# Adding the self-loop weight: four products with a diagonal matrix, or four VectorE instructions on the transposed blocks

## The chip, the cores and the metric

The kernel runs on one core of a Trainium2 chip. The metric is the device time of one execution in microseconds (us). The engines are called PE (TensorE), DVE (VectorE), ACT (ScalarE), POOL (GpSimd) and SP (SyncE). ACT and SP also issue the transfers from memory, each on a queue of its own.

## The reference, cut to what matters

Four graph layers run one after the other over the same dense matrix `adj` of 4096 x 4096 floats and node features `x` of 4096 x 128 floats. Only the first layer has a self-loop weight `beta`:

```python
# layer 0 (DEGREE)
inv_deg = 1.0 / (jnp.sum(adj, axis=1) + beta)
agg = adj @ x + beta[:, None] * x
x = layernorm(x + inv_deg[:, None] * agg @ kernel + bias)
# layer 1 (CONCAT): relu([x, adj @ x] @ W.T + b), residual, layernorm
# layer 2 (BATCHNORM): adj @ (x @ W) + b, batch norm, leaky relu, residual, layernorm
# layer 3 (SAGE): x @ W_self + (adj @ x / clip(deg, 1)) @ W_neigh, residual, layernorm
```

Everything is in float32, and `adj` (64 MB) is read four times.

## The kernel before, in words

A layer is cut into 8 chunks of 512 rows of `adj`. A chunk arrives as two slabs of 4 MB, each with half of the columns, in a ring `raw` of three slabs. Each slab is loaded in four parts: parts 0 and 1 by SP, parts 2 and 3 by ACT (`load_slab`). A slab's place is free (`free_slab`) once DVE has transposed its 8 pairs of blocks and, in the first layer, POOL has also folded it.

DVE's `turn` transposes one pair of 128-column blocks at a time into a ring `turned` of 8 pairs; 16 pairs, n = 0 to 15, make a chunk. PE's `multiply` takes the pair and adds two products to `agg`, a PSUM tile with a half for every second chunk. A float32 product is two PE instructions, so a pair is 4 instructions and a chunk 64. The order on every engine is written out by hand.

In the first layer the row sums of `adj` are also needed. POOL folds each slab in four pieces (`fold_slab`, L249), the halves of its rows added onto each other, and ACT sums each piece by 4 activations (`sum_rows`, L314). Four pieces are in flight, so a fold of the next slab waits until ACT has summed the piece before it in the same buffer. PE's `degrees` (L718) and the product with the weights (L739) for chunk c stand behind pair 1 of chunk c + 1 (`WEIGHTS_AT`). They wait for all 8 sums of chunk c. DVE's epilogue of chunk c stands behind pairs 10, 11, 12 and 14 of chunk c + 1.

The self-loop weight is added as follows. The 32 rows of `beta` and the weights `w1` are loaded, PE turns them in `place` (behind pair 3 of the first chunk), and ACT copies the result to `loop_rows` (L406) and `w1_t` (L408). POOL's `make_diagonal` (L258) builds four 128 x 128 matrices with `beta` on the diagonal for each chunk. PE's `add_loops` (L681) multiplies them with the chunk's own rows of `x`, 8 PE instructions, behind pair 12 (`OWN_AT`).

ACT's own order at the start is: the loads of `x` for chunks 0 to 7, with those of `beta`, `w1`, slab 1 and the constants between them; `load(2)`; `load(3)`; `sum_rows(0, 0)`; the copies L406 and L408; `load(4)`; `sum_rows(0, 1)`.

Of the kernel before, what the change touches and what calls it, by code (L numbers as in the profile page):

```python
# [11 lines left out]
CHUNKS = NODES // CHUNK  # L12
# [20 lines left out]
EPILOGUE_AT = (10, 11, 12, 14)  # L33


def pair_blocks(k, n):

    t, i = divmod(n, SLAB_PAIRS)
    if k == 0 and t == 0:
        piece, two = divmod(i, 2)  # L40
        return t, [(P * piece + QUAD * s, BLOCK_SET * s + piece) for s in (2 * two, 2 * two + 1)]
    s, h = divmod(i, 2)
    return t, [(P * b + QUAD * s, BLOCK_SET * (BLOCK_SET * t + s) + b) for b in (2 * h, 2 * h + 1)]


def gnn_layers(nc, x, adj, w_degree, bias_degree, self_loop, w_concat, bias_concat, w_batch, bias_batch,
# [9 lines left out]
    with ExitStack() as ctx:  # L56
        def sbuf(name, shape, dtype=f32):
            return ctx.enter_context(nc.sbuf_tensor(name, shape, dtype))

        def psum(name, shape):  # L60
            return ctx.enter_context(nc.psum_tensor(name, shape, f32))

        def sem(name):
            return ctx.enter_context(nc.semaphore(name))
# [16 lines left out]
        new = sbuf("new", [P, 2, BLOCK_SET, FEATURES])  # L81
        biased = sbuf("biased", [P, BLOCK_SET, FEATURES])
        own_rows = sbuf("own_rows", [P, BLOCK_SET, FEATURES])
        diagonal = sbuf("diagonal", [P, BLOCK_SET, P])
        normed_t = sbuf("normed_t", [P, 2, CHUNK])
        w1 = normed_t[:, 0, 0:2 * FEATURES]
        loops_raw = normed_t[0:BLOCKS, 1, 0:P]
# [41 lines left out]
        own_turned = psum("own_turned", [P, CHUNK])  # L129
        rows_turned = psum("rows_turned", [P, 2, CHUNK])  # L130
        sums = psum("sums", [P, CHUNK])
        y_rows = y[:, :].rearrange("p (b d) -> p b d", b=BLOCK_SET)
        y_own_rows = y_own[:, :].rearrange("p (b d) -> p b d", b=BLOCK_SET)

# [12 lines left out]
        def lanes(q):  # L147
            return slice(QUAD * q, QUAD * (q + 1))

        def columns(b):  # L150
            return slice(P * b, P * (b + 1))
# [8 lines left out]
        loops_turned, loops_placed = sem("loops_turned"), sem("loops_placed")  # L160
        w1_turned, w1_placed, self_made = sem("w1_turned"), sem("w1_placed"), sem("self_made")
        rows_folded, rows_summed = sem("rows_folded"), sem("rows_summed")
        diagonal_made, loops_added, biased_made = sem("diagonal_made"), sem("loops_added"), sem("biased_made")
        degree_done, degree_copied, inverse_ready = sem("degree_done"), sem("degree_copied"), sem("inverse_ready")
        agg_copied, y_done, y_read = sem("agg_copied"), sem("y_done"), sem("y_read")
        own_flipped, own_copied = sem("own_flipped"), sem("own_copied")
# [24 lines left out]
        def load_slab(engine, i, quadrants):  # L191
            k, t = divmod(i, SLABS)
            a, s = divmod(k % CHUNKS, BLOCK_SET)
            for q in quadrants:
                engine.dma_start(raw[lanes(q), i % RAW_RING, :, :], adj_slabs[a, s, t, q],  # L195
                                 ).then_inc(slab_loaded[i % RAW_RING], 16)

        def wait_slab(engine, i):
# [6 lines left out]
        @block.sync  # L205
        def _(sp):
            def store(c):
                sp.wait_ge(x_normed, CHUNKS * SAGE + c + 1)
                a, s = divmod(c, BLOCK_SET)
                for q in range(QUADRANTS):  # L210
                    sp.dma_start(out_by_chunk[a, s, q], even[lanes(q), chunk_blocks(c), :]).then_inc(stored, 16)

            for piece in range(PIECES):
                for q in (0, 2, 1, 3):
                    sp.dma_start(raw[lanes(q), 0, :, columns(piece)], adj_slabs[0, 0, 0, q][:, :, columns(piece)],
                                 ).then_inc(piece_loaded[piece], 16)
            for i in range(1, SLAB_COUNT):
                if i >= RAW_RING:
                    free_slab(sp, i)
                load_slab(sp, i, (0, 1))  # L220
                if i % SLABS == 0 and i >= SLABS * (CHUNKS * SAGE + 3):
                    store(i // SLABS - CHUNKS * SAGE - 3)
            for c in range(CHUNKS - 3, CHUNKS):
                store(c)
            sp.wait_ge(stored, LOAD * CHUNKS)

        @block.gpsimd
        def _(pool):
# [20 lines left out]
                    nc.gpsimd.tensor_tensor(folds[:, f], raw[:, i % RAW_RING, groups, 0:HALF],  # L249
                                            raw[:, i % RAW_RING, groups, HALF:WIDTH], ALU.add).then_inc(rows_folded, 1)  # L250

            def make_diagonal(c):
                if c == 0:
                    pool.wait_ge(loops_placed, 1)
                else:
                    pool.wait_ge(loops_added, c)
                for b in range(BLOCK_SET):
                    made = nc.gpsimd.tensor_scalar(diagonal[:, b, :], ident[:, :],  # L258
                                                   loop_rows[:, BLOCK_SET * c + b:BLOCK_SET * c + b + 1], None, ALU.mult)
                made.then_inc(diagonal_made, 1)  # L260

            def make_biased(c):
                pool.wait_ge(x_loaded[c], LOAD)
                if c == 0:
# [5 lines left out]
                                        ALU.add).then_inc(biased_made, 1)  # L270

            fold_slab(0)
            make_diagonal(0)
            make_biased(0)
            fold_slab(1)
            for c in range(1, CHUNKS):
                fold_slab(SLABS * c)
                make_diagonal(c)
                fold_slab(SLABS * c + 1)
                make_biased(c)  # L280
            nc.gpsimd.tensor_tensor(w3_self[:, :], w3_self[:, :], ident[:, :], ALU.add).then_inc(self_made, 1)
# [2 lines left out]
        def _(act):  # L284
# [107 lines left out]
                        free_slab(act, i)  # L392
                    load_slab(act, i, (2, 3))

            for c in range(CHUNKS):
                load_x(c)
                if c == 0:
                    load_loops()
                if c == 3:
                    load(1)  # L400
                    load_constants()
            load(2)
            load(3)
            sum_rows(0, 0)
            act.wait_ge(loops_turned, 1)
            nc.scalar.activation(loop_rows[:, :], sums[:, 0:BLOCKS], ACT.Copy).then_inc(loops_placed, 1)  # L406
            act.wait_ge(w1_turned, 1)
            nc.scalar.activation(w1_t[:, :, :], own_turned[:, 0:2 * FEATURES].rearrange("p (a b) -> p a b", a=2),  # L408
                                 ACT.Copy).then_inc(w1_placed, 1)
            load(4)  # L410
            sum_rows(0, 1)

# [65 lines left out]
        def _(dve):  # L478
# [8 lines left out]
            def turn(layer, c, n):  # L487
                k = CHUNKS * layer + c
                p = PAIRS * k + n
                t, ((f, _), (g, _)) = pair_blocks(k, n)  # L490
                i = SLABS * k + t
                if i == 0:
                    if n % 2 == 0:
                        dve.wait_ge(piece_loaded[n // 2], LOAD)
                elif n % SLAB_PAIRS == 0:
                    wait_slab(dve, i)
                if p >= TURNED_RING:
                    dve.wait_ge(pair_used, p - TURNED_RING + 1)
                held = raw[:, i % RAW_RING, :, :]
                if g - f == QUAD:  # L500
                    squares = held[:, :, f:f + 2 * QUAD].rearrange("p g (b j) -> p g b j", b=2)
                else:
                    squares = held.rearrange("p g (b v) -> p g b v", b=BLOCK_SET)[
                        :, :, f // P:f // P + 2, f % P:f % P + QUAD]
                nc.vector.transpose(turned[:, p % TURNED_RING].rearrange("p b (g r) -> p g b r", g=GROUPS), squares,  # L505
                                    ).then_inc(pair_turned, 1)

            def invert(c):
                dve.wait_ge(degree_copied, c + 1)
# [135 lines left out]
        def _(pe):  # L645
# [23 lines left out]
            def place():  # L669
                pe.wait_ge(loops_loaded, LOOPS)  # L670
                pe.wait_ge(ident_made, 1)
                nc.tensor.transpose(sums[:, 0:BLOCKS], loops_raw, ident[0:BLOCKS, 0:BLOCKS]).then_inc(loops_turned, 1)
                for a in range(2):
                    last = nc.tensor.transpose(own_turned[:, columns(a)], w1[:, columns(a)], ident[:, :])
                last.then_inc(w1_turned, 1)

            def add_loops(c):
                into = agg[:, c % 2, :].rearrange("p (q b j) -> p b q j", q=QUADRANTS, b=BLOCK_SET)
                pe.wait_ge(diagonal_made, c + 1)
                for b in range(BLOCK_SET):  # L680
                    last = nc.tensor.matmul(into[:, b], even[:, BLOCK_SET * c + b, :],  # L681
                                            diagonal[:, b, :].rearrange("p (q j) -> p q j", q=QUADRANTS),
                                            start=False, stop=False)
                last.then_inc(loops_added, 1)

            def flip_own(layer, c):
                n = own_count(layer, c)
# [78 lines left out]
            def chunk(layer, c, last_layer, last_c):  # L766
                for n in range(PAIRS):
                    multiply(layer, c, n)
                    if layer == DEGREE and c == 0 and n == 3:
                        place()  # L770
                    if last_c is not None and n == WEIGHTS_AT:
                        weights(last_layer, last_c)
                    if last_layer == CONCAT and n == 10:
                        flip_output(last_c)
                    if n == OWN_AT:
                        if layer == DEGREE:
                            add_loops(c)
                        elif layer != BATCHNORM:
                            flip_own(layer, c)
                    if last_layer == CONCAT and n == 12:  # L780
                        project(last_c)
                    if layer == SAGE and n == 14:
                        own_products(c)
# [41 lines left out]
```

## Time and profile before

| | |
|---|---|
| time, median of 3 runs | 1053.46 us (1050.64 to 1054.96) |
| the profiled execution: its time, its span | 1054.2 us, 1052.4 us |
| busy: PE, DVE, ACT, POOL | 92%, 72%, 21%, 17% of the span |
| DMA | 273.70 MB, 260 GB/s on the mean |
| granted TensorE clock, mean | 0.973 of full speed |

Busy shares are means over stages with different limits: the start, four layers and the crossing from the third layer to the fourth. The kernel before is best read stage by stage, from the chain of work that ended last.

### The profile page before, as it was taken

The numbers are of one execution on the slowest core, as the hardware profiler recorded it, in microseconds if no ns is written. First come the engines' busy times: TensorE is split into PE (matmuls) and PEld (weight loads), VectorE is DVE, ScalarE is ACT, GpSimd is POOL, SyncE is SP. The second block draws the span as 40 slices with busy tenths as digits, with TensorE's granted clock in tenths as the row PEclk, the third lists the DMA queues.
The fourth block names the chain that finished last, engine by engine and source line by source line (L and its number), as shares of the span: only waits on it lengthen the run. The fifth ranks groups of instructions, "written<-read, shape, count | busy, mean of one in ns | idle before, by whom it ended". The sixth has DMA issues, their size and how long they took to land.

```text
span 1052.4 us, 8140 instructions
## 1 busy us (share of the span) xinstructions
PE 967.1 (92%) x2659; PEld 462.1 (44%) x2659; DVE 756.1 (72%) x1107; ACT 220.1 (21%) x789; POOL 180.4 (17%) x116
## 2 busy tenths in 40 slices
PE   1646999999999999999999999999957899999996
PEld 0213444444444454555454444444423444444443
DVE  2134998888888777766777777777777977777771
ACT  0022655456541111111111000000014211011102
POOL 1308767787620000000000000000000000000000
PEclk9876999999999999999999999999988999999999
DMA  9999989999899888898888999999991499999900
GB/s 194 223 230 238 296 260 301 276 312 279 267 295 311 289 262 268 275 284 260 265 281 257 304 305 303 305 308 312 311 302 34 145 360 310 287 278 302 285 11 20
DMA packets 152362, 273.70 MB, mean 260 GB/s; under 512 B 6017, under 2 KB 23297, under 8 KB 152321
## 3 DMA queue, kind: packets, MB, share of 16 engines
q1 hardware_dynamic: 79584, 138.42, 44.7%
q10 hardware_dynamic: 72736, 134.77, 41.2%
q8 instruction: 21, 0.34, 0.1%
q14 instruction: 21, 0.16, 0.0%
HBM read 271.07 MB, written 2.10 MB: 260 GB/s over the span
## 4 chain that ended last, share of the span: by engine, by line
PE 85%; ACTq 5%; DVE 5%; DMA 3%; ACT 2%; issue 1%; DVEq 0%
PE agg L665 79%; DMA raw<-in_adj 3%; ACTq L288 3%; PE y L739 2%; DVE turned L505 2%; ACTq L293 1%; PE y_own L706 1%; PE y_own L755 1%; PE y L737 1%; DVE stats L550 1%; PE own_turned L694 1%; ACT projected L314 1%; PE agg L681 1%; ACTq L305 1%; ACTq L195 1%
## 5 line engine op out<-in xcount | busy, mean ns | idle before, releaser
L505 DVE STREAM_TRANSPOSE turned<-raw 128x1024 f32<-128x1024 f32 x512 | 623.8, 1235 | 259.7 <-PE agg L665 192.4
L665 PE MATMUL agg<-turned,odd 128*128 128x512 f32 x1024 | 451.8, 595 | 13.0 <-ACT odd L351 13.0
L665 PEld LDWEIGHTS agg<-turned,odd 128*128 128x128 f32 x1024 | 190.6, 191 | 235.3 <-issue 213.4
L665 PE MATMUL agg<-turned,even 128*128 128x512 f32 x512 | 234.1, 615 | 35.3 <-DMA even<-in_x 28.7
L665 PE MATMUL agg<-turned,projected 128*128 128x512 f32 x512 | 220.4, 592 | 0.0
L665 PEld LDWEIGHTS agg<-turned,even 128*128 128x128 f32 x512 | 99.6, 199 | 157.6 <-issue 143.6
L249 POOL TENSOR_TENSOR projected<-raw 128x1024 f32<-128x1024 f32 x64 | 149.0, 2365 | 86.8 <-ACT projected L314 49.1
L665 PEld LDWEIGHTS agg<-turned,projected 128*128 128x128 f32 x512 | 97.0, 190 | 121.0 <-issue 121.0
L314 ACT ACTIVATE projected<-projected 128x256 f32<-128x256 f32 x256 | 102.4, 402 | 17.2 <-DVE turned L505 13.7
L345 ACT ACTIVATE std<-var_eps 128x4 f32<-128x4 f32 x32 | 6.6, 206 | 235.2 <-DVE var_eps L557 235.1
L314 ACT ACTIVATION_READ_ACCUMULATOR projected<-projected 128x1 f32 x256 | 47.9, 187 | 0.0
L332 ACT ACTIVATE odd<-agg 128x512 f32<-128x512 f32 x8 | 4.8, 597 | 194.9 <-DVE bn_stats L525 194.9
L351 ACT ACTIVATE even<-new,minus_mean,rstd 128x128 f32<-128x128 f32 x64 | 26.4, 482 | 44.7 <-DVE minus_mean L572 44.7
L351 ACT ACTIVATE odd<-new,minus_mean,rstd 128x128 f32<-128x128 f32 x64 | 26.4, 482 | 41.4 <-DVE minus_mean L572 41.4
L550 DVE BATCH_NORM_STATS2 stats<-new 128x6 f32<-128x128 f32 x128 | 26.9, 272 | 0.3
L361 ACT ACTIVATE own_t<-own_turned 128x512 f32<-128x512 f32 x16 | 9.6, 597 | 77.6 <-PE own_turned L694 76.0
L339 ACT ACTIVATE agg_t<-agg 128x512 f32<-128x512 f32 x24 | 14.3, 596 | 52.2 <-PE agg L665 52.2
L258 POOL TENSOR_SCALAR diagonal<-ident,loop_rows 128x128 f32<-128x128 f32 x32 | 18.8, 613 | 28.8 <-ACT loop_rows L406 28.8
L681 PE MATMUL agg<-diagonal,even 128*128 128x128 f32 x64 | 9.5, 296 | 14.1 <-POOL diagonal L258 14.1
L543 DVE SCALAR_TENSOR_TENSOR new<-y,inv_degree,own_rows 128x128 f32<-128x128 f32 x32 | 8.7, 335 | 15.3 <-PE y L739 15.3
L681 PEld LDWEIGHTS agg<-diagonal,even 128*128 128x128 f32 x64 | 9.1, 209 | 18.2 <-POOL diagonal L258 14.9
L314 ACT ACT_TABLE_LOAD x1 | 1.3, 1283 | 71.5 <-issue 71.5
(71 smaller groups left out, 314.1 us busy)
## 6 DMA issues: line engine op xcount, KB each, us to landing
raw<-in_adj ACTq DMA_DIRECT2D x126, 1024.0 KB, 15.2
raw<-in_adj SPq DMA_DIRECT2D x126, 1024.0 KB, 13.9
raw<-in_adj SPq DMA_DIRECT2D x16, 256.0 KB, 9.0
even<-in_x ACTq DMA_DIRECT2D x32, 64.0 KB, 12.8
out<-even SPq DMA_DIRECT2D x32, 64.0 KB, 13.7
normed_t<-in_L_gnn_beta ACTq DMA_DIRECT2D x8, 2.0 KB
normed_t<-in_L_gnn_W ACTq DMA_DIRECT2D x1, 128.0 KB
w<-in_L_gnn_kernel ACTq DMA_DIRECT2D x1, 64.0 KB, 18.0
```

The source lines that it names most:

```text
L195: engine.dma_start(raw[lanes(q), i % RAW_RING, :, :], adj_slabs[a, s, t, q],).then_inc(slab_loaded[i % RAW_RING], 16)
L249: nc.gpsimd.tensor_tensor(folds[:, f], raw[:, i % RAW_RING, groups, 0:HALF], raw[:, i % RAW_RING, groups, HALF:WIDTH], ALU.add).then_inc(r ...
L258: made = nc.gpsimd.tensor_scalar(diagonal[:, b, :], ident[:, :], loop_rows[:, BLOCK_SET * c + b:BLOCK_SET * c + b + 1], None, ALU.mult)
L288: act.dma_start(even[lanes(q), chunk_blocks(c), :], x_by_chunk[a, s, q]).then_inc(x_loaded[c], 16)
L314: done = nc.scalar.activation(folds[:, f, g, :], folds[:, f, g, :], ACT.Copy, accum_out=row_parts[:, c % 2, t, at:at + 1])
L339: nc.scalar.activation(agg_t[:, :].rearrange("p (b q j) -> p b q j", b=BLOCK_SET, q=QUADRANTS), agg[:, e % 2, :].rearrange("p (q b j) -> p ...
L351: done = nc.scalar.activation(output_of(layer)[:, BLOCK_SET * c + b, :], new[:, e % 2, b, :], ACT.Identity, scale=rstd[:, e % 2, b:b + 1], ...
L505: nc.vector.transpose(turned[:, p % TURNED_RING].rearrange("p b (g r) -> p g b r", g=GROUPS), squares,).then_inc(pair_turned, 1)
L550: last = nc.vector.bn_stats(stats[:, e % 2, b, :], new[:, e % 2, b, :])
L665: last = nc.tensor.matmul(agg[:, k % 2, :], operand_of(layer)[:, at, :], turned[:, p % TURNED_RING, b, :], start=n == 0 and b == 0, stop=n ...
L681: last = nc.tensor.matmul(into[:, b], even[:, BLOCK_SET * c + b, :], diagonal[:, b, :].rearrange("p (q j) -> p q j", q=QUADRANTS), start=F ...
L739: last = nc.tensor.matmul(y[:, columns(b)], agg_t[:, columns(b)], by, start=layer != CONCAT, stop=True)
```

## The change: what it does

`beta` is added to `adj`'s own diagonal before the product, so that the matrix product itself gives `adj @ x + beta * x`. The two pairs of chunk c that hold its own columns are n = 2c and n = 2c + 1. Behind each of the two transposes DVE waits for its own result and then runs two SCALAR_TENSOR_TENSOR instructions on the 128 x 128 elements where the rows cross the columns: identity times `beta` plus the block. The identity lies in PSUM, in `rows_turned`, where PE's `place` now puts it by one more transpose. `make_diagonal`, `add_loops` and the tile `diagonal` are gone.

The very first chunk would need `loop_rows` at its first pair. It therefore takes its two slabs in the other order (`slab_part`), so that its own pairs become n = 8 and 9. The loads of `x` go round with it (chunks 4 to 7 first), and ACT makes the copies L406 and L408 ahead of `load(2)`.

```diff
+def slab_part(k, t):
+
+    return SLABS - 1 - t if k == 0 else t
...
             fold_slab(0)
-            make_diagonal(0)
             make_biased(0)
             fold_slab(1)
             for c in range(1, CHUNKS):
                 fold_slab(SLABS * c)
-                make_diagonal(c)
                 fold_slab(SLABS * c + 1)
                 make_biased(c)
...
-            for c in range(CHUNKS):
+            for c in (*range(BLOCK_SET, CHUNKS), *range(BLOCK_SET)):
                 load_x(c)
-                if c == 0:
+                if c == BLOCK_SET:
                     load_loops()
-                if c == 3:
+                if c == CHUNKS - 1:
                     load(1)
                     load_constants()
-            load(2)
-            load(3)
-            sum_rows(0, 0)
             act.wait_ge(loops_turned, 1)
             nc.scalar.activation(loop_rows[:, :], sums[:, 0:BLOCKS], ACT.Copy).then_inc(loops_placed, 1)
             act.wait_ge(w1_turned, 1)
...
+            load(2)
+            load(3)
+            sum_rows(0, 0)
             load(4)
             sum_rows(0, 1)
...
+                done = nc.vector.transpose(turned[:, p % TURNED_RING].rearrange("p b (g r) -> p g b r", g=GROUPS), squares)
+                own = [b for b, at in enumerate((first, second)) if layer == DEGREE and at // BLOCK_SET == c]
+                if own:
+                    step(done)
+                    if c == 0:
+                        dve.wait_ge(ident_placed, 1)
+                        dve.wait_ge(loops_placed, 1)
+                for b in own:
+                    at = (first, second)[b]
+                    crossing = turned[:, p % TURNED_RING, b].rearrange("p (q b r) -> p b q r", q=QUADRANTS, b=BLOCK_SET)[
+                        :, at % BLOCK_SET]
+                    done = nc.vector.scalar_tensor_tensor(out=crossing, in0=placed_ident, scalar=loop_rows[:, at:at + 1],
+                                                          in1=crossing, op0=ALU.mult, op1=ALU.add)
+                done.then_inc(pair_turned, 1)
...
+                nc.tensor.transpose(rows_turned[:, 0, 0:P], ident[:, :], ident[:, :]).then_inc(ident_placed, 1)
                 nc.tensor.transpose(sums[:, 0:BLOCKS], loops_raw, ident[0:BLOCKS, 0:BLOCKS]).then_inc(loops_turned, 1)
...
-            def add_loops(c):
-                into = agg[:, c % 2, :].rearrange("p (q b j) -> p b q j", q=QUADRANTS, b=BLOCK_SET)
-                pe.wait_ge(diagonal_made, c + 1)
-                for b in range(BLOCK_SET):
-                    last = nc.tensor.matmul(into[:, b], even[:, BLOCK_SET * c + b, :],
-                                            diagonal[:, b, :].rearrange("p (q j) -> p q j", q=QUADRANTS),
-                                            start=False, stop=False)
-                last.then_inc(loops_added, 1)
...
                     if n == OWN_AT:
-                        if layer == DEGREE:
-                            add_loops(c)
-                        elif layer != BATCHNORM:
+                        if layer in (CONCAT, SAGE):
                             flip_own(layer, c)
```

Three places show how the instructions move. The first is ACT at the start, from the second batch of `x` on: before, the copies (`loop_rows`, and `w1_t`, which the rows call `w_t`) stand behind the slab loads and the row sums (`projected,row_parts`).

```order
L288 DMA even<-in_x 32x4x128 x16
L195 DMA raw<-in_adj 32x16x512 x4
L314 ACT_TABLE_LOAD
L314 ACTIVATE projected,row_parts<-projected 128x256 x16
L406 ACTIVATE loop_rows<-sums 128x32
L408 ACTIVATE w_t<-own_turned 128x256
L195 DMA raw<-in_adj 32x16x512 x2
```

On ACT after the change, the same place:

```order
L283 DMA even<-in_x 32x4x128 x16
L398 ACT_TABLE_LOAD
L398 ACTIVATE loop_rows<-sums 128x32
L400 ACTIVATE w_t<-own_turned 128x256
L202 DMA raw<-in_adj 32x16x512 x4
L309 ACTIVATE projected,row_parts<-projected 128x256 x16
L202 DMA raw<-in_adj 32x16x512 x2
```

The table load and the two copies moved from behind the four slab loads (and the 16 sums) to ahead of them.

The second place is POOL in the first two chunks. Before, the diagonal matrices stand between the folds (`projected<-raw`) and the sum of `x` and the bias (`biased`):

```order
L249 TENSOR_TENSOR projected<-raw 128x1024 x4
L258 TENSOR_SCALAR diagonal<-ident,loop_rows 128x128 x4
L268 TENSOR_TENSOR biased<-even,bias 128x512
L249 TENSOR_TENSOR projected<-raw 128x1024 x8
L258 TENSOR_SCALAR diagonal<-ident,loop_rows 128x128 x4
L249 TENSOR_TENSOR projected<-raw 128x1024 x4
L268 TENSOR_TENSOR biased<-even,bias 128x512
```

On POOL after the change, the same place and the next chunk:

```order
L256 TENSOR_TENSOR projected<-raw 128x1024 x4
L265 TENSOR_TENSOR biased<-even,bias 128x512
L256 TENSOR_TENSOR projected<-raw 128x1024 x12
L265 TENSOR_TENSOR biased<-even,bias 128x512
L256 TENSOR_TENSOR projected<-raw 128x1024 x8
```

Nothing on POOL's row now needs `loop_rows`, and the fold of slab 1 follows that of slab 0 with only `biased` between.

The third place is DVE, from its first instruction to the first epilogue. Before, 27 transposes stand there in one row; after the change the row is cut four times:

```order
L500 STREAM_TRANSPOSE turned<-raw 128x16x2x32 x9
L511 SCALAR_TENSOR_TENSOR turned<-rows_turned,loop_rows,turned 128x4x32 x2
L500 STREAM_TRANSPOSE turned<-raw 128x16x2x32
L511 SCALAR_TENSOR_TENSOR turned<-rows_turned,loop_rows,turned 128x4x32 x2
L500 STREAM_TRANSPOSE turned<-raw 128x16x2x32 x9
L511 SCALAR_TENSOR_TENSOR turned<-rows_turned,loop_rows,turned 128x4x32 x2
L500 STREAM_TRANSPOSE turned<-raw 128x16x2x32
L511 SCALAR_TENSOR_TENSOR turned<-rows_turned,loop_rows,turned 128x4x32 x2
L500 STREAM_TRANSPOSE turned<-raw 128x16x2x32 x7
```

The first two cuts are pairs 8 and 9 of chunk 0, the next two pairs 2 and 3 of chunk 1. Chunks 5, 6 and 7 have theirs among the pairs behind which the epilogue stands.

## Rows read from the trace of the kernel before

**Rows 1.** The page's first part: busy us (share of span) x instructions.
```profile
PE 967.1 (92%) x2659; PEld 462.1 (44%) x2659; DVE 756.1 (72%) x1107; ACT 220.1 (21%) x789; POOL 180.4 (17%) x116
```

**Rows 2.** Chain that ended last, first layer: start us, us, what.
```profile
54.67 28.77 DMA raw<-in_adj
83.46 9.14 DVE turned L505 x8
...
93.42 6.50 ACT projected L314 x32
...
99.96 1.03 PE sums L718 x4
101.00 1.89 PE y L739 x8
102.89 20.25 PE agg L665 x44
123.14 0.89 PE agg L681 x8
124.03 8.59 PE agg L665 x20
132.61 0.35 PE sums L718 x4
132.96 0.99 PE y L739 x8
133.95 18.89 PE agg L665 x44
```

**Rows 3.** Timeline of the start: start us, us, engine, line, what, [idle before <- releaser].
```profile
33.60 0.24 PE L672 MATMUL sums<-ident,normed_t 32*128 32x32 f32 x1
...
42.66 6.06 PE L665 MATMUL agg<-turned,even 128*128 128x512 f32 x8 [5.01 <-DVE turned L505]
...
53.15 18.35 ACTq L195 DMA_DIRECT2D raw<-in_adj  x4
...
53.66 5.68 PE L665 MATMUL agg<-turned,even 128*128 128x512 f32 x8 [4.94 <-DMA even<-in_x]
...
71.54 1.28 ACT L314 ACT_TABLE_LOAD   x1 [71.54 <-issue]
...
79.22 0.18 ACT L406 ACTIVATE loop_rows<-sums 128x32 f32<-128x32 f32 x1
79.30 0.37 ACT L408 ACTIVATE w_t<-own_turned 128x256 f32<-128x256 f32 x1
79.50 2.35 POOL L258 TENSOR_SCALAR diagonal<-ident,loop_rows 128x128 f32<-128x128 f32 x4 [28.85 <-ACT loop_rows L406]
...
81.90 2.08 PE L681 MATMUL agg<-diagonal,even 128*128 128x128 f32 x8 [14.06 <-POOL diagonal L258]
83.03 9.34 POOL L249 TENSOR_TENSOR projected<-raw 128x1024 f32<-128x1024 f32 x4
...
92.45 0.92 ACTq L195 DMA_DIRECT2D raw<-in_adj  x2
```

**Rows 4.** One stretch: us, busy us of each engine (instructions), granted clock, DMA share, GB/s.
```profile
42.00:47.00 5.00, 4.34 (x5) 1.85 (x6) 1.64 (x2) 0.00 (x0) 5.00 (x3) 0.50 1.11 206
```

**Rows 5.** Six chunks from 132.61 us: sum and mean busy us of each engine.
```profile
sum 178.20, PE 178.20 PEld 86.36 DVE 156.93 ACT 96.60 POOL 123.98; mean PE 29.70 PEld 14.39 DVE 26.16 ACT 16.10 POOL 20.66
```

**Rows 6.** All waits of DVE from 132 to 311 us: total us, times, longest.
```profile
DVE turned L505 <- PE agg L665: 19.9, 26, 1.8
```

**Rows 7.** L543 in the first layer: count, ns min/median/max, first and last start.
```profile
L543 DVE SCALAR_TENSOR_TENSOR new<-y,inv_looped,biased x32: 339/343/352, 107.8 to 316.5; 128x128 f32<-128x128 f32 x32
```

**Rows 8.** A DVE line by form, 120 to 320 us: busy us, mean ns.
```profile
L512 DVE TENSOR_SCALAR clipped<-row_degrees 128x4 f32<-128x4 f32 x7 | 9.1, 1304 | 0.0
```

**Rows 9.** Timelines of DVE and ACT, two epilogues.
```profile
136.88 1.60 DVE L510 TENSOR_TENSOR degree<-row_degrees,loop_rows 128x4 f32<-128x4 f32 x1
138.51 0.18 DVE L511 RECIPROCAL inv_looped<-degree 128x4 f32<-128x4 f32 x1
...
164.55 0.69 ACT L323 ACTIVATE row_degrees<-sums 32x4 f32<-32x4 f32 x4 [5.04 <-DVE turned L505]
```

More of the change, by code:

```diff
@@ L33 @@
 EPILOGUE_AT = (10, 11, 12, 14)
+def slab_part(k, t):
+    return SLABS - 1 - t if k == 0 else t
 def pair_blocks(k, n):
-    t, i = divmod(n, SLAB_PAIRS)
-    if k == 0 and t == 0:
+    t, i = slab_part(k, n // SLAB_PAIRS), n % SLAB_PAIRS
+    if k == 0 and n < SLAB_PAIRS:
         piece, two = divmod(i, 2)
-        return t, [(P * piece + QUAD * s, BLOCK_SET * s + piece) for s in (2 * two, 2 * two + 1)]
+        return t, [(P * piece + QUAD * s, BLOCK_SET * (BLOCK_SET * t + s) + piece) for s in (2 * two, 2 * two + 1)]
     s, h = divmod(i, 2)
@@ L83, in gnn_layers @@
         own_rows = sbuf("own_rows", [P, BLOCK_SET, FEATURES])
-        diagonal = sbuf("diagonal", [P, BLOCK_SET, P])
         normed_t = sbuf("normed_t", [P, 2, CHUNK])
@@ L131, in gnn_layers @@
         sums = psum("sums", [P, CHUNK])
+        placed_ident = rows_turned[:, 0, 0:P].rearrange("p (q j) -> p q j", q=QUADRANTS)
         y_rows = y[:, :].rearrange("p (b d) -> p b d", b=BLOCK_SET)
@@ L162, in gnn_layers @@
         rows_folded, rows_summed = sem("rows_folded"), sem("rows_summed")
-        diagonal_made, loops_added, biased_made = sem("diagonal_made"), sem("loops_added"), sem("biased_made")
+        ident_placed, biased_made = sem("ident_placed"), sem("biased_made")
         degree_done, degree_copied, inverse_ready = sem("degree_done"), sem("degree_copied"), sem("inverse_ready")
@@ L193, in load_slab @@
             a, s = divmod(k % CHUNKS, BLOCK_SET)
+            part = slab_part(k, t)
             for q in quadrants:
-                engine.dma_start(raw[lanes(q), i % RAW_RING, :, :], adj_slabs[a, s, t, q],
+                engine.dma_start(raw[lanes(q), i % RAW_RING, :, :], adj_slabs[a, s, part, q],
                                  ).then_inc(slab_loaded[i % RAW_RING], 16)
@@ L214, in _ @@
                 for q in (0, 2, 1, 3):
-                    sp.dma_start(raw[lanes(q), 0, :, columns(piece)], adj_slabs[0, 0, 0, q][:, :, columns(piece)],
+                    sp.dma_start(raw[lanes(q), 0, :, columns(piece)], adj_slabs[0, 0, slab_part(0, 0), q][:, :, columns(piece)],
                                  ).then_inc(piece_loaded[piece], 16)
@@ L250, in fold_slab @@
                                             raw[:, i % RAW_RING, groups, HALF:WIDTH], ALU.add).then_inc(rows_folded, 1)
-            def make_diagonal(c):
-                if c == 0:
-                    pool.wait_ge(loops_placed, 1)
-                else:
-                    pool.wait_ge(loops_added, c)
-                for b in range(BLOCK_SET):
-                    made = nc.gpsimd.tensor_scalar(diagonal[:, b, :], ident[:, :],
-                                                   loop_rows[:, BLOCK_SET * c + b:BLOCK_SET * c + b + 1], None, ALU.mult)
-                made.then_inc(diagonal_made, 1)
             def make_biased(c):
@@ L393, in load @@
                     load_slab(act, i, (2, 3))
-            for c in range(CHUNKS):
+            for c in (*range(BLOCK_SET, CHUNKS), *range(BLOCK_SET)):
                 load_x(c)
-                if c == 0:
+                if c == BLOCK_SET:
                     load_loops()
-                if c == 3:
+                if c == CHUNKS - 1:
                     load(1)
                     load_constants()
-            load(2)
-            load(3)
-            sum_rows(0, 0)
             act.wait_ge(loops_turned, 1)
@@ L489, in turn @@
                 p = PAIRS * k + n
-                t, ((f, _), (g, _)) = pair_blocks(k, n)
-                i = SLABS * k + t
+                _, ((f, first), (g, second)) = pair_blocks(k, n)
+                i = SLABS * k + n // SLAB_PAIRS
                 if i == 0:
@@ L504, in turn @@
                         :, :, f // P:f // P + 2, f % P:f % P + QUAD]
-                nc.vector.transpose(turned[:, p % TURNED_RING].rearrange("p b (g r) -> p g b r", g=GROUPS), squares,
-                                    ).then_inc(pair_turned, 1)
+                done = nc.vector.transpose(turned[:, p % TURNED_RING].rearrange("p b (g r) -> p g b r", g=GROUPS), squares)
[12 more added lines that the diff above has]
+                done.then_inc(pair_turned, 1)
             def invert(c):
@@ L675, in place @@
                 last.then_inc(w1_turned, 1)
-            def add_loops(c):
-                into = agg[:, c % 2, :].rearrange("p (q b j) -> p b q j", q=QUADRANTS, b=BLOCK_SET)
-                pe.wait_ge(diagonal_made, c + 1)
-                for b in range(BLOCK_SET):
-                    last = nc.tensor.matmul(into[:, b], even[:, BLOCK_SET * c + b, :],
-                                            diagonal[:, b, :].rearrange("p (q j) -> p q j", q=QUADRANTS),
-                                            start=False, stop=False)
-                last.then_inc(loops_added, 1)
             def flip_own(layer, c):
```

## The prediction

> **What bounds the kernel now.** I read the page's busy shares first. PE is busy for 92% of the span [rows 1], so time is won where PE works less, or where it waits. Then I read the chain that ended last, in order of time [rows 2]. From 99.96 us on, the first layer's chain is PE alone: products, 0.89 us of `add_loops` once per chunk, the row-sum products and the weights. Seven chunks (1 to 7) show the 0.89 us. Six chunks in a row take 29.70 us each with PE busy for all of it [rows 5], and DVE waits there for nothing but PE [rows 6]. So in this stretch PE sets the pace, and neither transfers nor DVE do.
>
> Before 99.96 us it is different. The timeline [rows 3] shows two things that PE waits for. Slab 2, issued at 54.67, lands at 83.44 us, and DVE starts on chunk 1 at 83.46 [rows 2]. And the row sums of chunk 0 are complete only at 99.92, when 6.50 us of ACT activations end. Going back from there: ACT had to issue `load(4)` at 92.45, for which POOL had to end its fold (83.03 + 9.34 = 92.37). POOL began that fold late because it had sat 28.85 us in `make_diagonal` waiting for `loop_rows`, which ACT copied at 79.22, behind its slab loads and sums [rows 3]. PE's own wait of 14.06 us for `diagonal` lies ahead of the landing of slab 2 and is for the larger part no loss by itself; the late fold is.
>
> **The change part by part.**
>
> *Products with the diagonal.* 0.89 us of PE in each of chunks 1 to 7 go [rows 2]: 6.2 us. PE being always busy there, all of it lies on the path, if the others keep up (below).
>
> *POOL's order.* The fold of slab 1 now waits only for ACT's first sums. ACT issues the four slab loads `load(2)` and `load(3)` in 18.35 us from 53.15, then sums; the sums start at T. Before, T was 71.54 + 1.28 (table load) = 72.8. Now table load and copies stand ahead of the loads, 1.28 + 0.18 + 0.37 = 1.8 us. PE's `place` was done at 33.6 [rows 3], so ACT doesn't wait for it. Whether the loads end 1.8 us later is not shown. Bounds: not at all (T = 71.5), since 18.35 us for four issues means that ACT is held by a full queue, which a short pause lets drain; or fully (73.4). I take the first, as a held issue row is what the trace has. Then: four activations with their reads, 6.50 / 4 = 1.6, release the fold; 9.34 for the fold; 0.9 + 0.1 for `load(4)`; 6.50 for the last sums. Together T + 18.5 = 90.0 us, where the trace had 99.96.
>
> *Slab 2.* Its landing is the other condition. I keep 83.44, with 1.8 us more as the other bound, since the same transfers of the same sizes run in the same order. DVE needs 9.14 / 8 = 1.1 us for a pair, so PE starts chunk 1 at 84.6. PE will have been idle for several us by then. After 5.01 and 4.94 us of idleness the 8 instructions of two pairs took 6.06 and 5.68 us [rows 3], at a granted clock of 0.50, the 1.2 GHz level, in the first 5 us of the one [rows 4]. At the full level 8 take 8 x 18.89 / 44 = 3.4 us [rows 2]. I take 5.9, so pairs 0 and 1 end at 90.5.
>
> The Trainium skill, "TensorE: Matmul & The Clock Gate", section "What's actually happening", says that the array falls to half its clock when idle and gets the full one back only after it has been busy. It speaks against this change, because the `add_loops` at 81.90 had woken the array just ahead of slab 2; the clock row above agrees. With a warm array the pairs would end at 88.0 and the row sums alone would decide, 0.5 us earlier.
>
> So PE is ready for the weights at 90.5 and the sums at 90.0. Row-sum product and weights take 1.34 us in the steady part (132.61 to 133.95) and took 2.93 in the cold (99.96 to 102.89) [rows 2]; I take 1.5, as PE comes warm and without a pause. Pair 2 of chunk 1 then starts at 92.0 instead of 102.89: 10.9 us. Chunk 1 itself began cold, 20.25 us for 44 instructions against 18.89: another 1.4 us [rows 2].
>
> *The new DVE work.* Per chunk four SCALAR_TENSOR_TENSOR and two waits for its own transpose. The nearest row is L543: the same operation, 128 x 128, one input in PSUM, one in SBUF, 0.339 to 0.352 us over 32 instructions, all while POOL was folding in and out [rows 7]. The wait for an own result costs a gap of 0.03 us (136.88 + 1.60 to 138.51) [rows 9]; for a transpose behind which the next can't start early I take 0.1, and 0.34 as the upper bound. So 4 x 0.343 + 0.2 = 1.6 us per chunk. It hides behind PE: DVE is busy for 26.16 of 29.70 us [rows 5], and comes to 27.7 of the new 29.70 - 0.89 = 28.8. That is 1.1 us of slack where there were 3.5, with a ring of 8 pairs ahead of PE. Without that cover each us over would cost seven. The first chunk's DVE wait for `loop_rows` (now about 54.7) falls in a time when slab 2 is not there, and costs nothing. So do the additional transpose in `place` and POOL's missing 2.35 us per chunk.
>
> *Sum.* 10.9 + 1.4 + 6.2 = 18.5 us. From the profiled execution's 1054.2 that leaves 1035.7. The median lies 0.7 lower, and small stalls, from the slack just named, lie on the other side; I say 1036.
>
> **The rivals.**
>
> *The row-sum loop becomes the bound.* DVE's epilogue, ACT's normalization, its next load, POOL's fold and ACT's `copy_degrees` wait for each other in a ring. From an epilogue's start at 136.88 to the next chunk's copied row sums it took 164.55 + 0.69 - 136.88 = 28.4 us [rows 9], against 28.8 wanted. Where own pairs stand in the epilogue (chunks 5 to 7), 1.6 more make 30.0. Were all six chunks 2 to 7 late by 1.2, 7 us would be lost: 1043. For it: the slack of 0.4. Against: other chunks had less contention, and the ring of 8 pairs absorbs a few us before PE feels it.
>
> *The loads become the bound.* 8.39 MB per chunk in 28.8 us is 291 GB/s, over 282 now. If the transfers could not follow, six times 0.89 would be lost: 1041. Against it: DVE never waits for a slab from 132 to 311 us [rows 6].
>
> *The start is not won.* If slab 2 comes late, by some 8 us as ACT's place in the queues is lost, the 6.2 us and little more remain: about 1046 to 1049. Against it stand the same transfers in nearly the same order.
>
> *Slower: POOL holds the new DVE instructions.* DVE's L512, 128 x 4 elements, took 1.304 us on the mean while POOL was folding [rows 8], so some DVE instructions do wait for POOL's. If each new one waited for a whole piece, 9.34 / 4 = 2.34, DVE would need 26.16 + 4 x 2.34 + 0.2 = 35.7 us per chunk. From 83.46, seven chunks and two pairs then end at about 336, PE's next pair 1.7 later, where PE now stands at 132.61 + 178.20 = 310.8: about 27 slower, 1081. It decides from the point where 83.46 + 7D + 2.3 passes 309.1, D = 31.9, or 1.39 us per new instruction. Against it: L543 shows 0.352 at most.
>
> The Trainium skill, "SBUF — State Buffer", section "SBUF: two separate sides", gives a rule for who is held. GpSimd shares a port pair with VectorE as an exclusive lock, taken by VectorE instructions with two SBUF inputs or in a two-port mode. An instruction with a tensor in PSUM would not be held, and L543 agrees.
>
> **How the numbers follow.** What a measurement of this kernel can tell from no change is about 0.5%, 5 us. The forecast, 1033 to 1040 (the 1.8 us of ACT's pause lies in it), gets 0.62; better than 1033, because the start gains more, 0.04. The loop gets 0.14, the loads 0.08. The start not won gets 0.07, of which 0.04 is within 0.5%. The slower rival gets 0.05, of which 0.01 ends near no change. That makes faster 0.91, same 0.05, slower 0.04. The range 1031 to 1044 leaves out the last two cases.
>
> **What would show it.** In the changed profile: POOL's second fold starts near 73 us and ends near 82.5; the row-sum products stand near 90.5 in place of 99.96; the chain has 27.5 us of products per chunk and no L681; the new DVE instructions take 0.34 us each; DVE's waits for PE shrink but don't vanish. The prediction is wrong if slab 2 lands after 86 us, if PE waits for `turned` or for row sums in chunks 2 to 7, or if the new instructions take over 0.6 us.

## The result and the profile after

The changed kernel takes 1037.01 us, the median of 4 runs (1035.11 to 1039.21), where the kernel before took 1053.39 beside it. The ratio is 0.9848, with a 95% interval of 0.9819 to 0.9877: 16.4 us faster. The profiled execution is the slowest of the four, 1039.21 us with a span of 1037.4. In one experiment below two executions ran at a mean granted clock of 0.66 and 0.84, where all others had 0.97 to 0.99, and took 1493.39 and 1181.33 us; no number below uses them.

The chain that ended last, in order of time, answers to [rows 2]:

```profile
56.58 30.74 DMA raw<-in_adj
...
87.34 1.26 DVE turned L500
...
88.64 5.72 PE agg L672 x8
94.36 0.41 PE sums L717 x4
94.78 1.02 PE y L738 x8
95.79 27.47 PE agg L672 x64
123.26 0.35 PE sums L717 x4
123.61 0.99 PE y L738 x8
124.60 27.47 PE agg L672 x64
```

Pair 2 of chunk 1 starts at 95.79 in place of 102.89, 7.1 us earlier. A chunk then takes 27.47 + 0.35 + 0.99 = 28.81 us, and there is no row of a product with a diagonal any more. Before, the same pair of chunk 2 stood at 133.95; now it stands at 124.60, 9.35 us earlier: 7.1 and the first chunk's 2.25. Six more chunks (2 to 7) add 0.89 each. Together 14.7 us, of the 15.0 by which the two profiled executions differ.

The start, in the timeline (start us, us, what, [idle before <- releaser]), answers to [rows 3]:

```profile
55.15 1.28 ACT L398 ACT_TABLE_LOAD   x1 [55.15 <-issue]
55.24 1.30 ACTq L202 DMA_DIRECT2D raw<-in_adj  x1
...
56.44 0.20 ACT L398 ACTIVATE loop_rows<-sums 128x32 f32<-128x32 f32 x1
...
56.58 18.79 ACTq L202 DMA_DIRECT2D raw<-in_adj  x3
...
75.41 0.42 ACT L309 ACTIVATE projected<-projected 128x256 f32<-128x256 f32 x1 [18.50 <-issue]
...
77.31 9.24 POOL L256 TENSOR_TENSOR projected<-raw 128x1024 f32<-128x1024 f32 x4 [20.45 <-ACT projected L309]
...
86.64 0.91 ACTq L202 DMA_DIRECT2D raw<-in_adj  x2
```

Two things are to be seen. POOL's second fold begins 1.9 us after ACT's first sums, where it stood 10.2 us behind them before (83.03 against 72.8). And everything up to ACT's first slab load runs about 2 us later in this execution than in the one before (55.24 against 53.15), ahead of anything that the copies could delay; the landing of slab 2, 87.31, is 3.9 us later than before.

On DVE, the new instruction, the mean of six chunks from 123.26 us on, and all waits for PE from 80 to 310 us:

```profile
L511 DVE SCALAR_TENSOR_TENSOR turned<-rows_turned,loop_rows,turned x32: 341/348/352, 56.8 to 285.7; 128x128 f32<-128x128 f32 x32
```

```profile
sum 172.84, PE 172.84 PEld 81.00 DVE 163.00 ACT 96.61 POOL 113.58; mean PE 28.81 PEld 13.50 DVE 27.17 ACT 16.10 POOL 18.93
```

```profile
DVE turned L500 <- PE agg L672: 8.5, 8, 1.8
```

0.348 us in the median, for the 0.343 of L543 [rows 7]. DVE's 26.16 us per chunk [rows 5] became 27.17, with PE busy in all of 28.81. Its waits for PE fell from 19.9 us [rows 6] to 8.5, over a longer stretch.

### The profile page after: what moved, and what is told of

Same layout as the page of the kernel before. It is cut to its first block, busy times and chain, and to the rows that moved or that the text cites. A ratio compares the mean times of both kernels' runs of the same rounds, so it can differ in the third digit from the quotient of the medians.

```text
span 1037.4 us, 8016 instructions
## 1 busy us (share of the span) xinstructions
PE 958.7 (92%) x2596; PEld 452.9 (44%) x2596; DVE 763.1 (74%) x1139; ACT 220.3 (21%) x789; POOL 161.8 (16%) x84
## 4 chain that ended last, share of the span: by engine, by line
PE 86%; ACTq 5%; DVE 4%; DMA 3%; ACT 1%; issue 1%; DVEq 0%
PE agg L672 80%; DMA raw<-in_adj 3%; ACTq L283 3%; PE y L738 2%; DVE turned L500 1%; ACTq L288 1%; PE y_own L705 1%; PE y_own L754 1%; PE y L736 1%; DVE stats L557 1%; PE own_turned L693 1%; ACTq L300 1%; ACT normed_t L381 0%; ACTq L202 0%; DVE new L628 0%
## 5 line engine op out<-in xcount | busy, mean ns | idle before, releaser
L570 DVE SCALAR_TENSOR_TENSOR newton<-rstd,var_eps 128x4 f32<-128x4 f32 x32 | 16.3, 509 | 1.1
L318 ACT ACTIVATE row_degrees<-sums 32x4 f32<-32x4 f32 x32 | 5.3, 164 | 39.1 <-DVE turned L500 20.6
L738 PE MATMUL y<-w_t,agg_t 128*128 128x128 f32 x64 | 12.4, 275 | 0.0
```

Source lines behind the costliest of these rows:

```text
L570: step(nc.vector.scalar_tensor_tensor(out=scratch, in0=r, scalar=-0.5, in1=square, op0=ALU.mult, op1=ALU.mult))
L738: last = nc.tensor.matmul(y[:, columns(b)], agg_t[:, columns(b)], by, start=layer != CONCAT, stop=True)
```

## The experiments

Runs that were made together share the runs of the kernel before; their times are medians of 4 executions.

**One part alone: the copies early, the products kept.** In the kernel before, only ACT's order was changed.

```diff
-            load(2)
-            load(3)
-            sum_rows(0, 0)
             act.wait_ge(loops_turned, 1)
...
+            load(2)
+            load(3)
+            sum_rows(0, 0)
```

> The kernel before, with ACT's copies to loop_rows and w1_t ahead of load(2), and nothing else changed: diagonal matrices, products and the order of slabs and of x stay. Theory (the late fold of slab 1 costs the start, the products cost 0.89 us per chunk): POOL's second fold begins near 74 to 77 us in place of 83, the row-sum products of chunk 0 near 91 to 95 in place of 99.96, and the time falls by 8 to 12 us, to 1041 to 1045; chunks keep 29.7 us. Rival (all of the gain comes from the products that are gone): about 1053. Rival (the first chunk gains only when its own pairs come without products): under 3 us gained.

1041.77 us against 1052.88, ratio 0.9900 (0.9885 to 0.9914): 11.1 us from five lines of order. The chain that ended last, and POOL's second fold in the timeline:

```profile
52.78 29.06 DMA raw<-in_adj
...
83.17 6.40 PE agg L665 x8
89.57 0.35 PE sums L718 x4
89.92 0.99 PE y L739 x8
90.91 18.89 PE agg L665 x44
109.79 0.89 PE agg L681 x8
```

```profile
72.29 9.25 POOL L249 TENSOR_TENSOR projected<-raw 128x1024 f32<-128x1024 f32 x4 [15.85 <-ACT projected L314]
```

The fold begins at 72.29 us in place of 83.03, pair 2 of chunk 1 stands at 90.91 in place of 102.89, and the 0.89 us of products are still there. Both rivals fall: two thirds of the gain come without a single product being removed.

How the 12.0 us of the start divide can be read with two rows of the kernel before, PE's timeline behind its late product and its wait for the row sums (us in total, times, longest):

```profile
83.77 9.38 PE L665 MATMUL agg<-turned,even 128*128 128x512 f32 x20
```

```profile
PE sums L718 <- ACT projected L314: 6.8, 1, 6.8
```

The wait for the row sums, which the late fold caused, was 6.8 us, and the weights behind it took 2.93 us in place of 1.34, 1.6 more. The other 3.6 us lie ahead of it: the 20 instructions, three pairs of chunk 0 and two of chunk 1, ended at 93.15, where chunk 1's two pairs now end at 89.57. Of these 3.6, slab 2's earlier landing in this execution accounts for 1.6; the other 2.0 are pairs that had stood behind the product with the diagonal. So the late copies cost by the fold and, less, by the product that waited for them.

**The changed kernel once more.** Nothing edited.

> The changed kernel once more, for the spread of its start. Theory (the later landing of slab 2, 87.3 us against 83.4 before, is the transfers' own spread from execution to execution): another landing, anywhere from 82 to 88 us, and the time goes with it one for one. Rival (the changed order of slabs and of x costs about 4 us of transfers): 87 us again within 0.5. Time 1035 to 1039.

1036.25 us, ratio 0.9845 (0.9830 to 0.9859), in the same set as the run above. So the products and the new DVE work, with the changed order of slabs and of `x`, are together worth 1041.77 - 1036.25 = 5.5 us. The chain:

```profile
54.54 29.31 DMA raw<-in_adj
...
83.87 1.26 DVE turned L500
...
85.17 6.51 PE agg L672 x8
91.68 0.35 PE sums L717 x4
92.03 0.99 PE y L738 x8
93.02 27.47 PE agg L672 x64
```

The same program that had slab 2 at 87.31 now has it at 83.85, and pair 2 of chunk 1 at 93.02 in place of 95.79. The landing spreads by 3.5 us from execution to execution, and the profiled execution's later landing is no cost of the changed order. Whether a part below that spread comes from the order stays open.

**The other way round: the changed kernel with the copies late.** The five lines of ACT stand behind `sum_rows(0, 0)` again.

> The changed kernel with ACT's copies put back behind the first row sums, as before; no products, new DVE work, slabs of chunk 0 in the changed order. Theory (the place of the copies is worth most of the start's gain): DVE waits with pair 8 of chunk 0 until about 80 us, so pairs 8 to 15 end on PE near 97 and pair 2 of chunk 1 starts near 102 in place of 95.8: time 1042 to 1046. Rival (the landing of slab 2 alone sets the start): 1037, as with the copies early.

1044.64 us, ratio 0.9927 (0.9910 to 0.9943): 8.4 us slower than the changed kernel beside it. The chain that ended last:

```profile
71.09 1.28 ACT L309
72.38 6.49 ACT projected L309 x32
78.87 0.09 ACT loop_rows L401
...
79.85 19.40 PE agg L672 x40
99.25 0.35 PE sums L717 x4
99.60 0.99 PE y L738 x8
100.59 27.47 PE agg L672 x64
```

PE stands still until 79.85 for pair 8 of chunk 0, and pair 2 of chunk 1 starts at 100.59. The landing of slab 2 alone doesn't set the start. But the loss comes by another way than in the kernel before: POOL's second fold begins at 74.23 here, in good time, while DVE's first new instruction waits 25.9 us for `loop_rows` and PE behind it for pair 8; from 79.85 on PE is busy without a pause.

**The slower rival: the identity in SBUF.**

```diff
-        placed_ident = rows_turned[:, 0, 0:P].rearrange("p (q j) -> p q j", q=QUADRANTS)
+        placed_ident = ident[:, :].rearrange("p (q j) -> p q j", q=QUADRANTS)
```

> The changed kernel with the identity read from SBUF in place of PSUM, so that the new DVE instruction has both its blocks in SBUF. Theory (an instruction with two inputs in SBUF waits for POOL's instruction): the 32 new instructions take 1.0 us or more on the mean while POOL folds, DVE needs about 30 us per chunk or more against PE's 28.8, PE waits for DVE in the first layer, and the time is 1042 to 1055. Rival (place of the identity is of no effect): 0.35 us each and 1037.

1044.92 us, ratio 0.9926 (0.9907 to 0.9945), 8.7 us slower than the changed kernel beside it. First the new instruction's row from 80 to 310 us (count: ns min/median/max), then PE's waits in the same stretch:

```profile
L511 DVE SCALAR_TENSOR_TENSOR turned<-ident,loop_rows,turned x28: 337/1179/2469, 84.7 to 290.6; 128x128 f32<-128x128 f32 x28
```

```profile
PE agg L672 <- DVE turned L500: 8.5, 1, 8.5
PE sums L717 <- ACT projected L309: 6.2, 5, 1.6
```

The four fold pieces of POOL take 2.36 us each; the longest of the new instructions took 2.47, the median 1.18 and the mean 1.24, where the one with the identity in PSUM took 0.352 at most. Where POOL stood idle the place made no difference: between a fold that ended at 155.57 us and one that began at 161.15, two of them took 0.61 us together, as two do in the changed kernel. So an instruction with both blocks in SBUF is held by POOL's. The page "SBUF — State Buffer" of the Trainium skill, section "Who interferes with whom", says just that of instructions with two SBUF inputs against a GpSimd instruction that reads SBUF; the trace agrees. DVE became the bound, as I had worked out: from 90 to 300 us it was busy for 203.03 of 210 us, for 197.86 and 195.57 in the two profiles of the changed kernel. But the loss arrives at PE by another way: PE never waited for a pair after the start, but for row sums, 6.2 us in five waits. The late DVE made its epilogue late, ACT's normalization behind it, and ACT's sums behind that. That is the ring of the first rival.

**Double the new DVE work.** Each of the new instructions runs twice, so that `beta` counts twice in the product.

```diff
-                for b in own:
+                for again in range(2):
+                    if again and own:
+                        step(done)
+                    for b in own:
...
```

> The changed kernel with the new DVE instructions run twice, so that beta counts twice in the product: 4 more of 0.35 us and 2 more waits for DVE's own result per chunk, 1.5 to 1.6 us. Theory (DVE has about 1.6 us per chunk free behind PE, 27.2 busy of 28.8, and a ring of 8 pairs): the time stays at 1036 to 1039, and DVE's waits for PE in the first layer all but vanish. Rival (DVE or the ring of folds, sums and epilogues is already the bound in the first layer): 6 to 11 us slower, 1043 to 1047.

Two of its executions took 1034.56 and 1035.63 us. It was run again.

> The new DVE instructions run twice, as in the earlier run of this kernel, which two disturbed executions spoiled. Theory (DVE's free time covers 1.5 us more per chunk): 1035 to 1038, and DVE waits for PE under 5 us between 110 and 300 us. Rival (DVE is the bound): 1042 or more.

1036.66 us, ratio 0.9835 (0.9814 to 0.9855): no cost. All 64 instructions took 0.341 to 0.353 us. DVE's waits for PE from 110 to 300 us:

```profile
DVE turned L500 <- PE agg L675: 8.1, 7, 1.8
```

I had expected less than 5; in the same stretch they were 8.5 and 11.0 us in the two profiles of the changed kernel. DVE's busy time hardly rose either: 27.26 us per chunk, for 27.17 and 26.83, although the doubled work is 1.5 us. Other instructions had become shorter: from 130 to 300 us five small ones of the epilogue, on 128 x 4 elements (`degree`, `clipped`, `var_eps` and the two `newton`), took 20.0 us together in place of 26.1 and 24.5. [Rows 8] has one of that size at 1.304 us on the mean while POOL was folding; that their waits for POOL fell differently here fits, but is not shown. So the doubled work has no price, but the run doesn't tell how much of DVE's time is free, and neither does the sum of its durations.

**Slab 3 held back.** Slab 2 seemed to bound the start, and slab 3 shares the transfers with it. First both queues:

```diff
                 if i >= RAW_RING:
                     free_slab(sp, i)
+                if i == RAW_RING:
+                    wait_slab(sp, 2)
                 load_slab(sp, i, (0, 1))
...
             load(2)
-            load(3)
             sum_rows(0, 0)
+            load(3)
```

> The changed kernel with slab 3 held back: SP issues its parts only when slab 2 has landed, and ACT issues its parts behind the first row sums. Theory (slab 2's landing is the bound of the start, because slab 3, which is needed only by pair 8 of chunk 1, shares the transfers with it, and ACT's sums stand behind the issue of slab 3): slab 2 lands at 72 to 77 us, the row sums are complete by 80, pair 2 of chunk 1 starts at 82 to 86 in place of 93 to 96, time 1025 to 1031. Rival (the total of the transfers bounds the first layer): PE waits for slabs 3 to 6 instead, and the time stays at 1034 to 1038.

1037.43 us, ratio 0.9851 (0.9830 to 0.9873): nothing gained. The chain of transfers, and then PE's timeline:

```profile
53.50 21.03 DMA raw<-in_adj
...
74.98 19.35 DMA raw<-in_adj
```

```profile
82.58 10.46 PE L674 MATMUL agg<-turned,even 128*128 128x512 f32 x24
...
95.65 7.11 PE L674 MATMUL agg<-turned,even 128*128 128x512 f32 x12 [2.60 <-DVE turned L502]
104.09 12.60 PE L674 MATMUL agg<-turned,even 128*128 128x512 f32 x28 [1.33 <-DVE turned L502]
118.37 0.62 PE L719 MATMUL sums<-row_parts,fold 128*128 128x16 f32 x4 [1.68 <-ACT projected L311]
```

Slab 2 landed at 74.53, and pair 2 of chunk 1 started at 82.58, over 10 us earlier, as expected. But slab 3 landed at 94.33, pair 8 waited for it, and behind it epilogue, normalization and row sums followed as a chain of their own up to 118.37. Pair 2 of chunk 2 starts at 120.15, for 121.82 in the second run of the changed kernel. My theory of one late slab was wrong: the start needs slab 3 too, which points to the sum of the transfers up to it, and the ring comes right behind.

Each half alone did no better:

> As the run before, but only SP's parts of slab 3 are held back; ACT's order stays. Theory (SP's parts of slab 3 are what slab 2 shares the transfers with): slab 2 lands at 74 to 79 us, and as ACT's queue drains faster its sums begin at 64 to 68 instead of 71 to 75; time 1026 to 1033. Rival (ACT's order is what counts): as unchanged, 1036.

> Only ACT's order: its parts of slab 3 behind the first row sums; SP as in the changed kernel. Theory (the landing of slab 2 is the later of the two conditions, and SP's parts of slab 3 still share with it): row sums of chunk 0 complete by 80 us, but pair 2 of chunk 1 not before slab 2's landing at 82 to 87 plus 9: 1034 to 1037. Rival (the row sums are the bound): 1026 to 1031.

1037.10 us (ratio 0.9849, 0.9832 to 0.9866) and 1036.71 us (0.9838, 0.9810 to 0.9865). In the first, slab 2 landed at 74.94 and slab 3 at 96.06, as with both halves. In the second, ACT was held again at its loads until 85.93, so its last row sums came no earlier, and PE waited 0.7 us for them. That is another cause than the one I had given, the landing of slab 2, though by those 0.7 us alone.

**Larger rows for the first slab.** If the sum of the transfers bounds the start, a higher rate should shorten it. Slab 0 is loaded in four transfers in place of sixteen:

```diff
-            for piece in range(PIECES):
-                for q in (0, 2, 1, 3):
-                    sp.dma_start(raw[lanes(q), 0, :, columns(piece)], adj_slabs[0, 0, slab_part(0, 0), q][:, :, columns(piece)],
-                                 ).then_inc(piece_loaded[piece], 16)
+            for q in (0, 2, 1, 3):
+                sp.dma_start(raw[lanes(q), 0, :, :], adj_slabs[0, 0, slab_part(0, 0), q]).then_inc(piece_loaded[0], 16)
```

> The changed kernel with slab 0 loaded as four transfers of 1 MB (rows of 2 KB) in place of sixteen of 256 KB (rows of 512 B); everything else stays. Theory (the start is bound by the total of the transfers up to slabs 2 and 3, some 215 GB/s where small rows are among them and 300 later): DVE starts later, at 16 to 22 us, but slab 2 lands 3 to 6 us earlier (78 to 81 us), slab 3 too, and the time falls to 1030 to 1034. Rival (the rows' size is not what slows the start): slab 2 at 82 to 87, time 1035 to 1039.

1029.59 us (1028.93 to 1030.12), ratio 0.9766 (0.9750 to 0.9782): 24.3 us below the kernel before, and faster than the changed kernel by more than either one's spread. The transfers of the first 80 us, of the changed kernel's second run and then of this one:

```profile
DMA packets 19860, 17.20 MB, mean 215 GB/s; under 512 B 1621, under 2 KB 14805, under 8 KB 19859
```

```profile
DMA packets 14151, 18.43 MB, mean 230 GB/s; under 512 B 1453, under 2 KB 6445, under 8 KB 14150
```

1.23 MB more in the same time, with 5709 packets fewer. The Trainium skill's page "DMA: Bandwidth & Descriptors", section "Why small descriptors are slow (HBM only)", gives a fixed cost per packet as the reason. The runs agree in direction; its figures were not tried here, and fewer packets were not tried apart from fewer transfers. The chain:

```profile
64.78 19.77 PE agg L669 x40
84.55 0.35 PE sums L714 x4
84.90 0.99 PE y L735 x8
85.89 27.47 PE agg L669 x64
```

Pair 2 of chunk 1 stands at 85.89, 7.1 us ahead of 93.02. DVE starts later (24.73 us instead of 10.69 and 11.38 in the two profiles of the changed kernel), which costs nothing. PE starts pair 8 of chunk 0 at 64.78, behind the copies of ACT, and is busy from there on: it no longer waits for slab 2, which is ready at 76.31.

**Both together.** Slab 0 whole, and SP's parts of slab 3 held back.

> As the run before, and SP's parts of slab 3 held back until slab 2 has landed. Theory (slab 2's landing no longer sets the end by itself: behind it stand slab 3's landing and the ring of epilogue, normalization and row sums): no more than 1 us from the run before. Rival (with the transfers faster, the earlier slab 2 is worth its time): 4 to 8 us below it.

1029.22 us, ratio 0.9767 (0.9747 to 0.9787): no difference, as the ring would have it: slab 3 landed at 87.97, and pair 2 of chunk 2 starts behind the row sums at 113.79, for 114.69 in the run above.

## Why the prediction was right, and where it missed

The time came out at 1037.0 for 1036, by the mechanism that was given. That it is so close is in part luck: the forecast held 1 us for small stalls, and PE waited for nothing in chunks 2 to 7, while slab 2 landed later than forecast. Step by step:

*Products.* 0.89 us per chunk went from PE's row, and all of it reached the end: chunks of 28.81 us, and 5.5 us between the kernel with early copies and the changed one, for the 6.2 forecast. The difference of 0.7 is within the spread of their starts.

*The late fold.* Right in the main: the fold began at 77.31 and 73.85 for the forecast 73, and the order alone gave 11.1 us of the 12.3 (10.9 and 1.4) that were forecast for the start. With the copies late the change gives 8.2 us instead of 16.6; that shows what their place is worth to the new kernel, but not the fold, as DVE waits there for `loop_rows` itself. Of PE's wait of 14.06 us for `diagonal`, which the prediction called no loss for the larger part, about 2 us were loss.

*ACT's pause.* The bound "not at all" is the better one, for a reason that I had not seen: the queue's next issue begins at 55.24, 0.1 us after the table load at 55.15, so the engine's work doesn't stand ahead of it. The length of the four issues doesn't decide between the bounds: 18.35 us before, 20.1 and 18.8 in the two profiles after, 19.0 with the copies put back behind them.

*The landing of slab 2.* This is the term of the sum that was mis-sized in the profiled execution: 87.31 us against 83.44, beyond the 86 from which on the prediction had called itself wrong. The 10.9 us were 7.1 there, and 102.89 - 93.02 = 9.9 in the second. The row of one execution was taken for a constant, and it spreads by over 3 us.

*Pairs 0 and 1, the weights, the row sums.* 5.72 and 6.51 us for 5.9, 1.43 and 1.34 for 1.5; from T = 75.41 the last row sums ended 18.6 us later, for 18.5. The row-sum products stood at 94.36 and 91.68, for 90.5, the landing's spread again.

*DVE.* 0.348 us for 0.343; 27.17 us busy per chunk for 27.7, so 1.6 us of slack for 1.1. The same work once more still cost nothing, as DVE's busy time hardly rose with it.

*The rivals.* POOL doesn't hold the new instruction; with the identity in SBUF it does, at 1.24 us on the mean, under the 1.39 where I had put the turning point, and the kernel was slower than the changed one but still faster than before. The ring of epilogue and row sums was not the bound here, but it is the next one, as the held-back slab showed. The loads didn't fall behind in chunks 2 to 7.

## What to carry to other kernels

When a change removes work and also moves something, make each part alone before crediting either: here the smaller edit, copies moved ahead of the loads of two slabs in one engine's order, gave two thirds of the gain. An engine that waits long for one small input deserves a look even where its own wait costs nothing, as what stands behind it in its order may be late for someone else. And at a start that is bound by transfers, neither an earlier slab nor its order helps as long as the sum to the last one needed stays; fewer and larger rows did.

## What was not expected of the hardware

A table load and two copies on ACT did not delay the issue of the transfer that stands behind them in its order: 0.1 us from the start of the table load to the start of the issue, in each of the runs with early copies. The run with the whole first slab shows it best, as three issues fit there into 1.43 us, from 0.1 us behind the start of the table load on:

```profile
62.38 1.28 ACT L395 ACT_TABLE_LOAD   x1 [62.38 <-issue]
62.48 1.43 ACTq L202 DMA_DIRECT2D raw<-in_adj  x3
```

A VectorE instruction of 128 x 128 elements went from 0.35 us to 1.18 in the median and 2.47 at most by the place of one input, SBUF instead of PSUM. Two of them took 0.61 us together where POOL was idle.

How the first slab is cut moved the other transfers of the start as well: slab 2 was ready for DVE at 83.87 us with sixteen transfers in rows of 512 B, and at 76.31 with four in rows of 2 KB.
